# A decoder layer on eight cores: the cross-attention phase takes four heads over both query tiles instead of eight heads over one

### What is the reference?

```python
# per core: x is (256, 256), the context has 257 image keys and 1344 text keys, NH = 16 heads of 16
q = rms_norm(linear(x, q_w, q_b), norm_q_w)            # x is layer-normed before
k, v         = rms_norm(linear(ctx_txt, k_w, k_b)),         linear(ctx_txt, v_w, v_b)
k_img, v_img = rms_norm(linear(ctx_img, k_img_w, k_img_b)), linear(ctx_img, v_img_w, v_img_b)
txt_x = softmax(q @ k.T / 4) @ v                       # a softmax for each kind of key
img_x = softmax(q @ k_img.T / 4) @ v_img
x = x + linear(txt_x + img_x, o_w, o_b)
x = x + ffn(layernorm(x))                              # 8 experts, top 2, F = 256
```

### What was edited?

A phase is now one group of four heads over both query tiles. A step has 4 score matmuls of 256 columns and 4 products with V of 256 columns; the exponential is of 128x1024 as before. All of phase 0 needs the maxima of both query tiles: ahead of the steps now stand the 16 maxima of group 0, tile 0, most of group 1, tile 0, and the 16 of group 0, tile 1; among the steps of phase 0 stand the last of group 1, tile 0, and group 1, tile 1. Before, 32 maxima stood ahead of the steps and 32 among those of phase 0. Six heads' maxima are copied by ScalarE instead of eight. Output projection and layer norm of both tiles stand behind the last phase.

```diff
-HH = NH // 2
-PHASES = [(0, 0), (1, 0), (0, 1), (1, 1)]
-NPH = len(PHASES)
+GH = NH // NG
+NPH = NG
...
-COPIED = [(0, 2, 3, 5, 6), (3,), (3,), (3,)]
+COPIED = {(0, 0): (0, 2), (0, 1): (0, 2), (2, 0): (3,), (3, 0): (3,)}
...
-    early = maxima(0)
+    early = maxima(0, 0) + maxima(1, 0)
...
-    ev += some(len(early)) + [("mred", 0), ("mpost", 0), ("qr", 1), ("wd", 0), ("wd", 1), ("wrd",), ("xb", 0), ("xb", 1)]
+    ev += some(6) + [("qr", 1)] + some(4) + [("qx", 1, 0)] + maxima(0, 1)
+    ev += [("mred", 0), ("mpost", 0), ("qx", 1, 1), ("wd", 0), ("wd", 1), ("wrd",), ("xb", 0), ("xb", 1)]
...
-        units = maxima(ph)
+        units = early + maxima(1, 1) if ph == 1 else maxima(ph, 0) + maxima(ph, 1)
...
-    for at, steps in ((30, [("atr", 0)]), (32, [("oproj", 0)]), (33, [("ln3", 0)]), (35, [("cT", 0)])):
-        end[at] += steps
...
-    ev += [("pv", XSTEP - 1), ("oev", NPH - 1), ("otr", NPH - 1), ("atr", 1), ("oproj", 1), ("ln3", 1), ("cT", 1)]
+    ev += [("pv", XSTEP - 1), ("oev", NPH - 1), ("otr", NPH - 1), ("atr", 0), ("atr", 1), ("oproj", 0), ("oproj", 1), ("ln3",),
+           ("cT", 0), ("cT", 1)]
...
-                    for h in range(HH):
-                        mm = pe.matmul(psum[0:kn, b + h // 4, (h % 4) * P:(h % 4 + 1) * P], KS[half][0:XROWS, h // 4, h % 4, t * P:t * P + kn],
-                                       QS[0:XROWS, 2 * half + h // 4, h % 4, qt * P:(qt + 1) * P], start=True, stop=True)
+                    for h in range(GH):
+                        mm = pe.matmul(psum[0:kn, b + h // 2, (h % 2) * S:(h % 2 + 1) * S], KS[g // 2][0:XROWS, g % 2, h, t * P:t * P + kn],
+                                       QS[0:XROWS, g, h, :], start=True, stop=True)
...
-                        for h in range(HH):
-                            gg, r = divmod(h, 4)
-                            mm = pe.matmul(OBv[32 * r:32 * r + VW, v // (MIX + 1), gg * P:(gg + 1) * P], Vc[0:kn, v, HH * half + h, :],
-                                           PX[0:kn, s % XP_RING, gg, r * P:(r + 1) * P],
-                                           start=(v == 0 and gg == 0), stop=(v == KT_TILES and gg == 1), skip_group_check=True,
-                                           tile_position=(0, 32 * r))
+                        for h in range(GH):
+                            mm = pe.matmul(OBv[32 * h:32 * h + VW, v // (MIX + 1), :], Vc[0:kn, v, GH * g + h, :],
+                                           PX[0:kn, s % XP_RING, h // 2, (h % 2) * S:(h % 2 + 1) * S],
+                                           start=(v == 0), stop=(v == KT_TILES), skip_group_check=True,
+                                           tile_position=(0, 32 * h))
```

More of the change, by code:

```diff
@@ L111, in key_kinds, with maxima @@
     return [(w, max(k0, a), min(k1, b)) for w, a, b in ((0, 0, N_TXT), (1, N_TXT, NKEY)) if max(k0, a) < min(k1, b)]
-COPIED = [(0, 2, 3, 5, 6), (3,), (3,), (3,)]
-COPIES = [(ph, h) for ph in range(NPH) for h in COPIED[ph]]
-def maxima(ph):
+COPIED = {(0, 0): (0, 2), (0, 1): (0, 2), (2, 0): (3,), (3, 0): (3,)}
+def maxima(g, u):
     out, behind = [], []
-    for h in range(HH):
-        units = [("mx", ph, h, c) for c in range(NCHK)]
+    for h in range(GH):
+        units = [("mx", g, u, h, c) for c in range(NCHK)]
         out += units[:2] + behind + units[2:]
-        behind = [("hm", ph, h)] if h in COPIED[ph] else []
+        behind = [("hm", g, u, h)] if h in COPIED.get((g, u), ()) else []
     return out + behind
@@ L212, in schedule @@
         end[s1] += [("mpost", ph)]
-    for at, steps in ((2, [("qx", 1, 0), ("qx", 1, 1)]), (4, [("qx", 1, 2), ("qx", 1, 3)])):
-        end[at] += steps
+    end[2] += [("qx", 1, 2), ("qx", 1, 3)]
     for ph in range(NPH - 1):
         mid[KT_TILES * (ph + 1) + 2] += [("otr", ph)]
-    for at, steps in ((30, [("atr", 0)]), (32, [("oproj", 0)]), (33, [("ln3", 0)]), (35, [("cT", 0)])):
-        end[at] += steps
     for e, at in ((0, 14), (1, 24), (2, 32), (3, 40)):
@@ L247 @@
 SCHEDULE = schedule()
+COPIES = [e[1:] for e in SCHEDULE if e[0] == "hm"]
 MISC1 = dict.fromkeys(("ct", "kv", "kt", "xT", "q", "qx", "mx", "mpost"), (6, 7))
@@ L318, in decoder_layer @@
         q_rstd = sb("q_rstd", [P, NT])
[L319 to L322, removed]
+        xmax = sb("xmax", [P, NPH, GH, NT, NCHK])
+        mtop = sb("mtop", [P, 2, GH, NT])
+        mneg = sb("mneg", [P, 2 * GH * NT])
+        mT = sb("mT", [2 * GH * NT, P], BF16)
         junk = sb("junk", [P, D])
@@ L528, in _ @@
                     wait_read(sp, *e)
-                    half, qt = PHASES[arg[0]]
-                    sp.dma_start(QS[KROWS:XROWS, 2 * half:2 * half + 2, :, qt * P:(qt + 1) * P].rearrange("p g h n -> p (g h) n"),
-                                 mT[:, :]).then_inc(m_rows, 16)
+                    sp.dma_start(QS[KROWS:XROWS, arg[0], :, :], mT[:, :]).then_inc(m_rows, 16)
                 elif kind_ == "wrd":
@@ L695, in _ @@
                 elif kind_ == "mx":
[L697 to L700, removed]
+                    g, u, h, c = arg
+                    if (h, c) == (0, 0):
                         pe.wait_ge(ks_loaded[g], 16 * NPART)
-                        wait_read(pe, "qx", qt, g)
+                        wait_read(pe, "qx", u, g)
                     k0, kn = MAX_CHUNKS[c]
-                    pe.matmul(dst[:, 0:kn], QS[0:KROWS, g, h % 4, qt * P:(qt + 1) * P], KS[half][0:KROWS, h // 4, h % 4, k0:k0 + kn],
+                    pe.matmul(dst[:, 0:kn], QS[0:KROWS, g, h, u * P:(u + 1) * P], KS[g // 2][0:KROWS, g % 2, h, k0:k0 + kn],
                               start=True, stop=True).then_inc(done, 1)
@@ L707, in _ @@
                     pe.wait_ge(mneg_ready, arg[0] + 1)
-                    pe.transpose(dst[0:2 * HH, 0:P], mneg[:, :], ident[:, :]).then_inc(done, 1)
+                    pe.transpose(dst[0:2 * GH * NT, 0:P], mneg[:, :], ident[:, :]).then_inc(done, 1)
                 elif kind_ == "st":
                     s = arg[0]
-                    ph, t = divmod(s, KT_TILES)
-                    half, qt = PHASES[ph]
+                    g, t = divmod(s, KT_TILES)
                     kn = key_count(t)
@@ L719, in _ @@
                     if t == 0:
-                        pe.wait_ge(m_rows, 16 * (ph + 1))
-                    for h in range(HH):
-                        mm = pe.matmul(psum[0:kn, b + h // 4, (h % 4) * P:(h % 4 + 1) * P], KS[half][0:XROWS, h // 4, h % 4, t * P:t * P + kn],
-                                       QS[0:XROWS, 2 * half + h // 4, h % 4, qt * P:(qt + 1) * P], start=True, stop=True)
+                        pe.wait_ge(m_rows, 16 * (g + 1))
+                    for h in range(GH):
+                        mm = pe.matmul(psum[0:kn, b + h // 2, (h % 2) * S:(h % 2 + 1) * S], KS[g // 2][0:XROWS, g % 2, h, t * P:t * P + kn],
+                                       QS[0:XROWS, g, h, :], start=True, stop=True)
                     mm.then_inc(done, 1)
@@ L726, in _ @@
                     s = arg[0]
-                    ph, t = divmod(s, KT_TILES)
-                    half = PHASES[ph][0]
+                    g, t = divmod(s, KT_TILES)
                     kn = key_count(t)
@@ L732, in _ @@
                         wait_all_read(pe, [("kv", k) for k in range(KT_TILES)])
-                    if t == 0 and ph:
-                        pe.wait_ge(o_evac, ph)
+                    if t == 0 and g:
+                        pe.wait_ge(o_evac, g)
                     wait_read(pe, "st", s)
                     for v in v_slots(t):
-                        for h in range(HH):
-                            gg, r = divmod(h, 4)
-                            mm = pe.matmul(OBv[32 * r:32 * r + VW, v // (MIX + 1), gg * P:(gg + 1) * P], Vc[0:kn, v, HH * half + h, :],
-                                           PX[0:kn, s % XP_RING, gg, r * P:(r + 1) * P],
-                                           start=(v == 0 and gg == 0), stop=(v == KT_TILES and gg == 1), skip_group_check=True,
-                                           tile_position=(0, 32 * r))
+                        for h in range(GH):
+                            mm = pe.matmul(OBv[32 * h:32 * h + VW, v // (MIX + 1), :], Vc[0:kn, v, GH * g + h, :],
+                                           PX[0:kn, s % XP_RING, h // 2, (h % 2) * S:(h % 2 + 1) * S],
+                                           start=(v == 0), stop=(v == KT_TILES), skip_group_check=True,
+                                           tile_position=(0, 32 * h))
                     mm.then_inc(pv_done, 1)
@@ L747, in _ @@
                     for kd in range(2):
-                        for gg in range(2):
-                            o = (2 * kd + gg) * P
-                            mm = pe.transpose(dst[:, o:o + P], Osb[:, kd, gg * P:(gg + 1) * P], ident[:, :])
+                        for u in range(NT):
+                            o = (2 * kd + u) * P
+                            mm = pe.transpose(dst[:, o:o + P], Osb[:, kd, u * P:(u + 1) * P], ident[:, :])
                     mm.then_inc(done, 1)
```

(45 more changed lines are left out.)

### What does the profiler show before the change?

How to read it: one execution, slowest core, us unless ns; L and a number is a source line. 1 busy time by engine, 2 the same in 40 slices (tenths; PEclk the granted TensorE clock), 3 DMA queues, 4 the chain that set the end, 5 groups by cost and what they waited for, 6 DMA issues and landing times.

```text
span 293.2 us, 5613 instructions; the slowest of 8 cores (285.4 to 293.2 us)
## 1 busy us (share of the span) xinstructions
PE 233.3 (80%) x2249; PEld 171.0 (58%) x2252; DVE 159.2 (54%) x368; ACT 137.4 (47%) x268; POOL 61.0 (21%) x71
## 2 busy tenths in 40 slices
PE   1089999997889769761989998996799847999692
PEld 0056656576768547320555665664466526999692
DVE  4013237436872552888659889889811041563633
ACT  0121423475972043641486585584488702663420
POOL 5000230123130220131290060060000000064800
PEclk9999999999999999997699999999999965899799
DMA  6699980000003999998600300240030000006001
GB/s 147 118 299 260 300 224 6 2 0 2 0 0 82 127 125 124 126 124 99 217 6 2 94 18 2 72 148 0 3 111 2 2 0 2 0 9 208 0 2 36
DMA packets 18776, 22.73 MB, mean 78 GB/s; under 512 B 2395, under 2 KB 15388, under 8 KB 18750
## 3 DMA queue, kind: packets, MB, share of 16 engines
q1 hardware_dynamic: 18750, 22.37, 35.9%
HBM read 16.24 MB, written 0.26 MB: 56 GB/s over the span
## 4 chain that ended last, share of the span: by engine, by line
PE 55%; DVE 23%; DMA 6%; issue 6%; ACT 4%; POOL 3%; SPq 1%; DVEq 0%; ACTq 0%
PE psum L740 8%; PE psum L661 8%; PE psum L554 7%; PE psum L722 7%; PE psum L559 6%; PE psum L704 6%; PE psum L641 4%; DVE xmax L1090 4%; DMA ks_made<-in_L_xattn_v_b 4%; DVE copied L1094 4%; PE psum L631 2%; DMA w<-in_L_ffn_Wd 2%; DVE PA L1007 2%; DVE ks_wq L1052 1%; DVE attn L1120 1%
## 5 line engine op out<-in xcount | busy, mean ns | idle before, releaser
L902 ACT ACTIVATE PX<-psum 128x1024 f32<-128x1024 f32 (+1 forms) x52 | 53.3, 1024 | 26.0 <-PE psum L722 25.3
L1090 DVE TENSOR_REDUCE xmax<-psum 128x1 f32<-128x448 f32 (+1 forms) x104 | 53.1, 556 | 15.3 <-PE psum L704 14.9
L1240 POOL TENSOR_TENSOR w3p<-w,w3p 128x1536 fp32r<-128x1536 f32 x8 | 28.3, 3540 | 37.4 <-ACT w3p L920 37.0
L740 PE MATMUL psum<-PX,Vc 128*17 128x128 f32 (+1 forms) x896 | 35.0, 278 | 1.0 <-ACT PX L902 0.5
L661 PE MATMUL psum<-ks_made 128*128 128x512 f32 (+2 forms) x56 | 26.5, 632 | 9.0 <-DMA ks_made<-in_L_xattn_v_b 8.5
L554 PE MATMUL psum<-XT,w3p 128*128 128x256 f32 x192 | 27.3, 304 | 1.0 <-issue 1.0
L554 PEld LDWEIGHTS psum<-XT,w3p 128*128 128x128 f32 x192 | 26.5, 213 | 1.4 <-issue 1.4
L740 PEld LDWEIGHTS psum<-PX,Vc 128*17 128x17 f32 (+1 forms) x896 | 20.1, 97 | 10.4 <-issue 6.4
L704 PE MATMUL psum<-ks_wq,QS 112*128 112x448 bf16 x64 | 20.1, 359 | 4.5 <-DVE xmax L1090 4.5
L704 PE MATMUL psum<-ks_made,QS 112*128 112x448 bf16 x64 | 18.4, 338 | 4.0 <-DVE xmax L1090 2.8
L1028 DVE TENSOR_TENSOR ctxk<-psum,ks_made 128x256 f32<-128x256 f32 (+2 forms) x14 | 5.9, 421 | 25.2 <-PE psum L661 25.2
(11 more groups left out here) (153 smaller groups left out, 361.5 us busy)
## 6 DMA issues: line engine op xcount, KB each, us to landing
ks_made<-kp SPq DMA_DIRECT2D x14, 200.1 KB, 9.3
ks_wq<-kp SPq DMA_DIRECT2D x14, 200.1 KB, 20.8
ks_wq<-in_L_attn_Wq SPq DMA_DIRECT2D x4, 512.0 KB, 12.2
wo<-in_L_attn_Wo SPq DMA_DIRECT2D x1, 2048.0 KB, 13.6
w<-in_L_ffn_Wg SPq DMA_DIRECT2D x8, 256.0 KB, 3.2
w<-in_L_ffn_Wu SPq DMA_DIRECT2D x8, 256.0 KB, 3.8
w<-in_L_ffn_Wd SPq DMA_DIRECT2D x8, 256.0 KB, 4.3
ctxk<-in_ctx SPq DMA_DIRECT2D x1, 768.0 KB, 12.0
```

The costliest lines, as they stand in the source:

```text
L740: mm = pe.matmul(OBv[32 * r:32 * r + VW, v // (MIX + 1), gg * P:(gg + 1) * P], Vc[0:kn, v, HH * half + h, :], PX[0:kn, s % XP_RING, gg, r ...
L902: act.activation(PX[0:kn, s % XP_RING, :, :], psum[0:kn, b:b + 2, :], ACT.Exp, scale=float(XD) ** -0.5).then_inc(done, 1)
L1090: dve.tensor_reduce(xmax[:, ph, h, c:c + 1], src[:, 0:MAX_CHUNKS[c][1]], X_AXIS, ALU.max).then_inc(done, 1)
L1240: pool.tensor_tensor(w3p[:, ex % W_RING, 1, :, :, :], w3[:, ex % W_RAW, :, :, :], w3p[:, ex % W_RING, 0, :, :, :].bitcast(F32), ALU.subtra ...
```

### What were the times without the change?

| | |
|---|---|
| measured, median of 2 | 299.08 us (297.92 to 300.24) |
| the profiled execution | 295.01 us; its span 293.2 us, slowest of 8 cores (285.4 to 293.2) |
| maxima ahead of the steps | 116.0 to 140.2 us |
| phase 0 | 140.2 to 167.2 us |
| phase 1 | 167.2 to 191.4 us: PE busy 23.09, DVE 20.93, ACT 16.32 |
| phase 2 | 191.4 to 216.0 us: PE busy 20.20, DVE 19.83, ACT 14.15 |
| phase 3 | 216.0 to 233.6 us: PE busy 16.63, DVE 1.04, ACT 14.77 |
| from the last step to the experts | 233.6 to 244.8 us: PE busy 4.04, DVE 4.41 |

### What was predicted before the run?

In the steps TensorE was taken to set the pace, ScalarE close behind. Terms +7 - 6 - 1.5 - 4.5 - 1 + 2.7 sum to -3.3 us; predicted 295.5 us, 8 times in 10 between 291 and 299.5.

### Faster or slower?

The kernel now needs 2.3% more time.

The changed kernel takes 300.94 us (median, 298.30 to 306.51) beside 294.30 us for the kernel before on the same chips: the ratio is 1.0234, 95% interval 1.0184 to 1.0283. By this ratio it is slower by 6.9 us, where 3.3 us less was forecast. (The 299.08 us given for the kernel before came from its first two runs, which were among its longest.) The profiled execution took 301.30 us.

A forecast was written before the change was run, and what follows sets the result against it.

The forecast's parts named there:

- 13 more maxima at 556 ns, with fewer heads copied, add 7 us ahead of the steps: Ahead of the steps, VectorE busy 19.30 of 24.20 us: some 13 more maxima at 556 ns add 7 us.
- the second tile's query chain: Rival: chain uncovered, maxima ahead cost 9 us, products gain nothing, kernel takes 301 us; slower by over 2% had chance 0.08.
- The products gain 0.13 us a step, being limited by issue: Products with V in the steps: 35 ns a record looks issue-limited, so halved instructions save about 0.13 us a step.
- Phase 0 loses 6 us: Phase 0: maxima's matmuls about 3 us, two transposes 0.5, shorter steps 1.7 and some waits for VectorE go, 6 us less.
- Phases 1 and 2 lose 1.5 and 4.5 us: Phase 1 loses 1.5 us; phase 2 the same plus tile 0's projection and layer norm, holding VectorE's queue 3.3 us: 4.5.
- Phase 3 loses 1 us: Phase 3: shorter steps take 1 us off, the exponentials capping the gain at 0.08 us a step.
- The cap by ScalarE, 1.07 us a step: Phase 3: two exponentials take 2.14 us, 1.07 a step, capping the products' gain at 0.08 us a step.
- The projection of both tiles last adds 2.7 us behind phase 3: Behind phase 3: the other tile's projection (2.04 us, partly overlapped) and doubled additions, statistics and copies of 0.4 each add 2.7 us.

### Why was the prediction wrong?

**The main cause.** A phase (13 steps, one a tile of 128 keys) of the changed kernel takes a group of four heads over both query tiles (tile 0 and tile 1, 128 queries each), so the first step of cross-attention waits for the maxima of both. Tile 1's attention output, layer norm, query projection, normalisation and split end 21.6 us after the first maximum of tile 0, and only then can its 16 maxima begin, with nothing beside them: 9.9 us, then 3.2 us until the first step. The stretch ahead of the steps grew from 23.3 to 34.7 us on the median core, +11.4, and the rest of the kernel gave back only a part. With those 16 maxima left out the stretch was 10.0 us shorter and the kernel took 290.2 us instead of 300.9 (phases 1 and 2 were shorter too, by 2.2 and 2.9 us, for a reason given below). With nothing of the change but this order put into the old kernel, its stretch ahead grew by 12.4 us and it went from 296.7 to 305.9 us, ratio 1.030.

**"13 more maxima at 556 ns, with fewer heads copied, add 7 us ahead of the steps": the step that failed at the start.** It priced VectorE's work where a chain of dependences ends last. With all maxima of group 1, tile 0, moved among the steps, 13 of them out of this stretch, it stayed at 34.5 us, though VectorE was busy 11.94 instead of 18.41 us up to tile 1's first maximum. The extra maxima of tile 0 were free, hidden under the chain; the ones of tile 1 behind it cost 10 us. The stretch grew by 11.4 us, 4.4 more than forecast. The prediction did name a slower start through "the second tile's query chain", but priced it at 9 us and gave it to the unlikely side. That its 301 us lies beside the measured 300.94 is luck: it added 2 us to 299.08, and the change cost 6.9 us over 294.30. To see the chain in the profile before, one had to ask when tile 1's queries were ready. There their normalisation and split began at 137.71 us, behind the reduction of all maxima (core 4, by timeline), and no step of phase 0 needed them:

```profile
136.77 0.17 DVE L1102 TENSOR_SCALAR mneg<-mtop 128x16 f32<-128x16 f32 x1 [0.17 <-DVE mtop L1101]
...
137.71 0.46 DVE L1077 SCALAR_TENSOR_TENSOR qraw<-qraw,q_rstd,norm_q 128x256 f32<-128x256 f32 x1
```

**"The products gain 0.13 us a step, being limited by issue": this failed too, and it weighs more in the sum.** The forecast took 1.7, 1.5, 1.5 and 1 us off the four phases for it, 5.7 us in all, which didn't come. The products with V took 0.55 us of a step in both forms, and their busy time was 35.0 us in 896 records and 35.6 in 448. With each wide matmul of the changed kernel's steps made as two of 128 columns the ratio to the kernel before was 1.023, the same as without, and phase 3 took 17.5 us instead of 17.3. At 35 ns for 128 columns and 70 for 256 the four strips were already limited by their columns. The scores did the same, at 56 and 110 ns, as forecast. The Trainium skill, in "TensorE: Matmul & The Clock Gate", section "Back-to-back issue gap", gives the isolated gap between matmuls as columns over 2.4 GHz plus 2.5 ns, and about 81 ns a matmul of 128 columns for a sustained stream of weight loads and matmuls. The scores here are such pairs, four or eight in a row, and they follow the first figure, which comes to 56 ns at 128 columns and 109 at 256, and not the second. By the first figure one matmul in the place of two saves 2.5 ns, an estimate; the last steps of phase 2 took 1.11 us with wide matmuls and 1.13 with narrow ones.

**"Phase 0 loses 6 us": right in size, wrong in one part.** It fell from 27.3 to 21.6 us, -5.7. Putting 13 maxima back into it cost 3.4 us, so they carry most of that; shorter steps, which the forecast counted 1.7 us for, had no part in it, as with narrow matmuls phase 0 took 21.65 us. The other 2.3 us aren't separated; two of the four transposes of tile 1's queries left phase 0 as well.

**"Phases 1 and 2 lose 1.5 and 4.5 us": they changed by +1.9 and -3.0.** The gain of phase 2 is the projection and layer norm of tile 0 that left it: with them alone moved in the old kernel, phase 2 lost 3.3 us. The rest of the forecast was the shorter step, which doesn't exist. The +1.9 of phase 1 lies in its fifth to seventh step, where VectorE's addition into attn is held up by a long operation of GpSimd (the rows stand in the last section). Those three steps take 6.3 to 8.9 us on the eight cores of the changed kernel and 5.6 to 6.8 on those of the kernel before; the other ten take 16.5 and 16.8 us on every core. Over the cores of all kernels with the new phases the length of phase 1 goes with the hold:

| | addition takes | phase 1 takes |
|---|---|---|
| old phases, and the same with the projection last, 16 cores | 2.02 to 3.23 us | 22.4 to 23.7 us |
| new phases, 3 cores | 0.29 to 0.97 | 21.2 to 21.6 |
| new phases, 12 cores | 1.84 to 2.32 | 22.5 to 23.0 |
| new phases, 15 of 17 cores (the others 23.3 and 23.7) | 2.36 to 3.44 | 24.6 to 25.4 |

So in the new phases a hold longer than about 2.35 us costs about 1.6 us more than its own length, and six of the changed kernel's eight cores have one. On its slowest core TensorE waits twice for VectorE behind the hold, which is the likely reason:

```profile
180.12 0.36 PE L698 MATMUL psum<-ks_wq,QS 112*128 112x448 bf16 x1 [1.00 <-DVE xmax L1082]
182.12 0.40 PE L698 MATMUL psum<-ks_wq,QS 112*128 112x257 bf16 x1 [1.64 <-DVE xmax L1082]
```

Phase 2 has the same three steps. With tile 1's 16 maxima left out its addition wasn't held on five of eight cores (0.29 to 0.39 us), and there it took 20.0 us. This is read from traces alone; no run moved GpSimd's work.

**"Phase 3 loses 1 us": -0.2.** The cap by ScalarE, 1.07 us a step, was not what held it. The step stayed at TensorE's scores and products.

**"The projection of both tiles last adds 2.7 us behind phase 3": +3.3 on the median core.** The mechanism was right, and the size goes by TensorE's granted clock. On core 2 the eight records of the projection took 1.97 us at a granted clock of 1.00, and the way from the last product with V to the first matmul of an expert 12.6 us, 1.7 more than before. On core 0 they took 3.56 us at 0.53, and it took 14.2, 3.3 more; seven of the eight cores are like this one. The 2.04 us that the forecast took for one tile were four records at 0.50, the lower clock too. Here are the projection rows of core 2 and of core 0, by timeline:

```profile
242.35 1.97 PE L755 MATMUL psum<-xo_w,attnT 128*128 128x256 f32 x8 [0.35 <-ACT attnT L903]
```

```profile
239.64 3.56 PE L755 MATMUL psum<-xo_w,attnT 128*128 128x256 f32 x8 [0.35 <-ACT attnT L903]
```

Taken with what phase 2 gives back, this part is a gain: the old kernel with projection and layer norm of both tiles last took 291.2 us, ratio 0.990.

The sum: +11.4 ahead, -5.7, +1.9, -3.0 and -0.2 in the phases, +3.3 behind them and +0.3 in the experts are +8.0 us of medians; whole kernels differ by 6.9. The forecast's terms come to -3.3 us (from 299.08 that is 295.8, and 295.5 was stated), so by medians they miss 11.3 us: 4.4 at the start, 3.4 in phase 1, 1.5 in phase 2, 0.8 in phase 3, 0.3 in phase 0, 0.6 behind the phases and 0.3 in the experts, which it left out. The loss itself is the start; in the miss, the 5.7 us that wider matmuls didn't bring weigh more than the start's 4.4.

### What carries over to other kernels?

Before a regrouping makes the first step need more inputs, read when the last of them is ready and what can only begin behind it; work of a busy engine under that chain is free, and a few microseconds behind it are paid in full. Halving the number of matmuls at the same columns gains next to nothing where the record's spacing already grows with its columns: compare it for two widths that the trace has before counting on it. A layer norm among steps that VectorE paces can cost more than the same layer norm done once for both tiles behind the steps, where VectorE has little else to do: this alone took the old kernel from 294.6 to 291.2 us. And where phases of the same work differ between cores, look for GpSimd's long operations beside VectorE's additions.

### What did the hardware show?

The products with V, fp32, 17 rows in each of four strips, cost TensorE 35 ns a record of 128 columns and 70 of 256, while one record lasts 273 and 380 ns: the strips overlap, and the rate goes by columns.

Where TensorE idles between short bursts it stays at the lower of its two clocks, 1.2 GHz: the granted clock is 0.50 over the 13.1 us ahead of the first step, in which it is busy 5.78 of 9.90 and 0.80 of 3.20 us. The projection of tile 1's queries, ahead of that, took 2.05 us on every core of the changed kernel. In the kernel before it took as long on four cores, at a granted clock of 0.50 (core 0), and 1.10 to 1.17 us on the other four, at 1.00 (core 4).

VectorE's small addition of two SBUF operands into attn took 0.29 us where GpSimd was idle, and 3.44 us where GpSimd was in a long operation of its own. These are the timeline rows of the changed kernel; both end within 0.15 us of each other:

```profile
176.13 3.45 POOL L1233 TENSOR_TENSOR w3p<-w,w3p 128x1536 fp32r<-128x1536 f32 x1
176.29 3.44 DVE L1112 TENSOR_TENSOR attn<-otmp 128x128 f32<-128x128 f32 x1
...
240.94 0.29 DVE L1112 TENSOR_TENSOR attn<-otmp 128x128 f32<-128x128 f32 x1
```

On every core where the addition began during this operation it ended 0.14 to 0.16 us behind it. Where it began sooner it waited for no more than GpSimd's cast, which stands just before, and took 0.29 to 0.97 us, as here with tile 1's 16 maxima left out (core 4):

```profile
165.01 1.47 POOL L1233 CAST w3p<-w 128x1536 fp32r<-128x1536 f32 x1 [11.17 <-DMA w<-in_L_ffn_Wd]
165.65 0.97 DVE L1114 TENSOR_TENSOR attn<-otmp 128x128 f32<-128x128 f32 x1
166.55 3.45 POOL L1235 TENSOR_TENSOR w3p<-w,w3p 128x1536 fp32r<-128x1536 f32 x1
```

The Trainium skill, in "GPSIMD Engine Reference", section "Specifications", says that the two engines share their SBUF interfaces and contend where VectorE has two SBUF inputs. The trace agrees, and shows the size: the addition is held until GpSimd's operation ends.
